# A four-layer graph network on one core: more exact sums in the second edge layer, one-hots by four tiles, node stages written out

### What does this kernel compute?

```
def _L1_gnn_ref(x, edge_attr, edge_index, W_e, b_e, W1, b1, g1, beta1, W2, b2, g2, beta2, eps):
    src, dst = (edge_index[0], edge_index[1])
    msg = jax.nn.relu(x[src] + edge_attr @ W_e + b_e)
    aggr = jax.ops.segment_sum(msg, dst, num_segments=x.shape[0])
    h = (1.0 + eps) * x + aggr
    h = jax.nn.silu(_bn(h @ W1 + b1, g1, beta1))
    h = h @ W2 + b2
    return jax.nn.silu(_bn(h, g2, beta2))
...
x = _layernorm(x + _L0_gnn_ref(x, L0_gnn_weight, src, dst, edge_weight), axis=-1)
x = _layernorm(x + _L1_gnn_ref(x, edge_attr_64, edge_index, ...), axis=-1)
x = _layernorm(x + _L2_gnn_ref(x, edge_attr_4, edge_attr_8, edge_index, ...), axis=-1)   # begins with x0 @ W_up0, x1 @ W_up1
x = _layernorm(x + _L3_gnn_ref(x, src, dst, deg, ...), axis=-1)                           # x @ W_self + mean @ W_neigh + bias
```

### Which lines change?

- L1 edges: every second tile (before: every fourth) is summed as high part and rest, each with its own pair of buffers; the one-hot rows of four tiles are made by one VectorE instruction with broadcast operands, before by four. The one-hots are all fp32r.
- Node stage between L1 and L2: the Silu is done in place on 16 pieces of 512 columns instead of 64 pieces of 128; the norm is written once, in place, instead of twice; the square roots are taken for four blocks at a time; and the three passes over the blocks (back, turn, up) run in one loop of 22 steps, the later ones 5 and 6 blocks behind the first. All loops are unrolled.
- Node stage between L2 and L3: TensorE transposes straight out of the accumulator; ScalarE's copy of it is gone. L3's first weight, bias and beta are loaded at the start of L2's edges, its second weight and gamma during L3's edges; VectorE waits for the first three only. The clearing of the accumulator waits for half of the transposes.

```diff
@@ -210,11 +210,10 @@
         parts = [sb(f"parts{k}", [P, H8, 2 * EA], F32R, s1) for k in range(2)]
         rowT = [sb(f"rowT{k}", [P, 4 * P], F32R, s1) for k in range(4)]
         msg = [sb(f"msg{k}", [P, D], F32, s1) for k in range(4)]
-        oh1 = sb("oh1", [P, H8, P], F32, s1)
-
-        msg_hi = sb("msg_hi", [P, D], F32R, s1)
-        msg_lo = sb("msg_lo", [P, D], F32R, s1)
-        oh1_r = [sb(f"oh1_r{k}", [P, P], F32R, s1) for k in range(2)]
+        oh1 = sb("oh1", [P, H8, P], F32R, s1)
+
+        msg_hi = [sb(f"msg_hi{k}", [P, D], F32R, s1) for k in range(2)]
+        msg_lo = [sb(f"msg_lo{k}", [P, D], F32R, s1) for k in range(2)]
         s1.close()
 
         s1d = ExitStack()
...
@@ -283,8 +282,9 @@
         ef_rows = acc[:, 11776:11776 + P]
         early = Mlp(acc[:, 9344:10112], acc[:, 10112:11776])
         late = Mlp(wbuf[:, 0:768], wbuf[:, 2048:3712])
-        w3 = wbuf[:, 0:4096].rearrange("p (k n) -> p k n", k=8)
-        bias3, gamma3, beta3 = (wbuf[:, 4096 + D * k:4096 + D * (k + 1)] for k in range(3))
+        w_self = wbuf[:, 2048:4096].rearrange("p (k n) -> p k n", k=4)
+        w_neigh = wbuf[:, 0:2048].rearrange("p (k n) -> p k n", k=4)
+        bias3, gamma3, beta3 = wbuf[:, 5120:5632], wbuf[:, 4096:4608], wbuf[:, 6656:7168]
 
         own = acc[:, NT * D:2 * NT * D].rearrange("p (n d) -> p n d", d=D)
         acc2 = acc[:, :].rearrange("p (n d) -> p n d", d=2 * D)
...
-                for s in range(2):
-                    n = i * 2 + s
-                    sp.wait_ge(sem("L1_ub"), n + 1)
-                    gate(sp)
-                    sp.dma_start(table[1][bass.ds(n * P, P), :], gath[s][:, :]).then_inc(sem(f"L1_st{s}"), 16)
-
-            turns(sp, NT // 2, up)
+            for n in range(NT):
+                sp.wait_ge(sem("L1_ub"), n + 1)
+                sp.dma_start(table[1][n * P:n * P + P, :], gath[n % 2][:, :]).then_inc(sem(f"L1_st{n % 2}"), 16)
 
...
@@ -429,23 +424,19 @@
             for H in range(HALVES0, HALVES):
                 store_hidden(H)
             sp.wait_ge(sem("mlp_st"), 64 * HALVES)
+            load(w_self, a["w3"].rearrange("(k p) n -> p k n", p=P)[:, 0:4, :], "s_dense")
+            load(bias3, a["bias"], "s_dense")
+            load(beta3, a["beta"], "s_dense")
             with sp.Fori(1, TURNS - 1) as i:
                 stack2(i)
             stack2(TURNS - 1)
 
-
-            def nodes3(i):
-                for s in range(2):
-                    n = i * 2 + s
-                    sp.wait_ge(sem("x_norm"), 2 * NT + n + 1)
-                    gate(sp)
-                    sp.dma_start(table[2][bass.ds(n * P, P), :], x_res[:, bass.ds(n, 1), :]).then_inc(sem("L2_st"), 16)
-
-            turns(sp, NT // 2, nodes3)
-            sp.wait_ge(sem("L2_mm"), NT)
-            load(w3, a["w3"].rearrange("(k p) n -> p k n", p=P), "s_dense")
-            for k, name in enumerate(("bias", "gamma", "beta")):
-                load((bias3, gamma3, beta3)[k], a[name], "s_dense")
+            for n in range(NT):
+                sp.wait_ge(sem("x_norm"), 2 * NT + n + 1)
+                sp.dma_start(table[2][n * P:n * P + P, :], x_res[:, n, :]).then_inc(sem("L2_st"), 16)
+            sp.wait_ge(sem("L3_seg"), 4 * U)
+            load(w_neigh, a["w3"].rearrange("(k p) n -> p k n", p=P)[:, 4:8, :], "s_dense")
+            load(gamma3, a["gamma"], "s_dense")
 
             for n in range(NT):
...
@@ -545,12 +536,13 @@
             onehot2(TURNS - 1, U - 2)
             onehot2(TURNS - 1, U - 1)
 
-            pool.wait_ge(sem("L2_hs"), 1)
+            pool.wait_ge(sem("L2_acc"), NG)
             pool.memset(seen[:, :, :].bitcast(F32), 0.0).then_inc(sem("s_az"), 1)
-            pool.wait_ge(sem("L2_hs"), NT)
+            pool.wait_ge(sem("L2_ntr"), NT // 2)
             pool.memset(acc[:, 0:NT * D], 0.0).then_inc(sem("s_az"), 1)
             gather(3, table[2], "L2_st", 16 * NT, "seg")
 
+            pool.wait_ge(sem("s_dense"), 16 * 8)
             for n in range(NT):
                 pool.wait_ge(sem("L3_t"), n + 1)
                 t = t3[n % 2]
...
@@ -733,9 +725,9 @@
                 turn, j, T = at_t
                 k = j % 4
                 act.wait_ge(sem("L1_add"), T + 1)
-                if k == 3:
+                if k % 2:
                     wait(act, sem("L1_seg"), T - 3)
-                nc.scalar.activation(msg_hi[:, :] if k == 3 else msg[k][:, :], msg[k][:, :], ACT.Relu).then_inc(sem("L1_relu"), 1)
+                nc.scalar.activation(msg_hi[k // 2][:, :] if k % 2 else msg[k][:, :], msg[k][:, :], ACT.Relu).then_inc(sem("L1_relu"), 1)
 
             def high1(i, hh):
                 at_h = ahead(i, hh, 2, TURNS)
...
@@ -823,42 +815,35 @@
             nc.scalar.activation(bstd[:, 0:4], bmv[:, 0:4, 1], ACT.Sqrt, bias=eps_ln[:, :]).then_inc(sem("L1_bstd"), 1)
             act.wait_ge(sem("L1_bn"), 2)
 
-            def act1(i):
-                for s in range(2):
-                    n = i * 2 + s
-
-                    wait(act, sem("L1_btr"), n - 1)
-                    for g in range(4):
-                        ins = nc.scalar.activation(gath[2 + s][:, P * g:P * g + P], hT[:, g, bass.ds(n * P, P)], ACT.Silu,
-                                                   bias=bshift[:, g:g + 1], scale=bscale[:, g:g + 1])
-                    ins.then_inc(sem("L1_sT"), 1)
-
-            turns(act, NT // 2, act1)
-
-            act.wait_ge(sem("L1_mv"), 1)
-            nc.scalar.activation(nstd[:, :], nmv[:, :, 1], ACT.Sqrt, bias=eps_ln[:, :]).then_inc(sem("L1_std"), 1)
-
-            def keep1(i, ss):
-                at_n = ahead(i, ss, 2, NT // 2)
-                if at_n is None:
-                    return
-                _, s, n = at_n
+            def silu2(piece):
+                c, g = divmod(piece, 4)
+                at = hT[:, g, c * 512:c * 512 + 512]
+                nc.scalar.activation(at, at, ACT.Silu, bias=bshift[:, g:g + 1], scale=bscale[:, g:g + 1]).then_inc(sem("L1_sT"), 1)
+
+            def root1(c):
+                act.wait_ge(sem("L1_mv"), 4 * c + 4)
+                nc.scalar.activation(nstd[:, 4 * c:4 * c + 4], nmv[:, 4 * c:4 * c + 4, 1], ACT.Sqrt, bias=eps_ln[:, :])\
+                    .then_inc(sem("L1_std"), 1)
+
+            def keep1(n):
                 act.wait_ge(sem("L1_utr"), n + 1)
                 wait(act, sem("L1_umm"), n - 1)
-                nc.scalar.activation(gath[6 + s][:, :], bank[2 + s][:, :], ACT.Copy).then_inc(sem("L1_uT"), 1)
-
-            keep1(0, 0)
-
-            def up1(i):
-                for s in range(2):
-                    n = i * 2 + s
-                    keep1(i, s + 1)
-                    act.wait_ge(sem("L1_umm"), n + 1)
-
-                    wait(act, sem(f"L1_st{s}"), i * 16)
-                    nc.scalar.activation(gath[s][:, :], bank[4 + s][:, :], ACT.Copy, scale=P ** -0.5).then_inc(sem("L1_ub"), 1)
-
-            turns(act, NT // 2, up1)
+                nc.scalar.activation(gath[6 + n % 2][:, :], bank[2 + n % 2][:, :], ACT.Copy).then_inc(sem("L1_uT"), 1)
+
+            def up1(n):
+                act.wait_ge(sem("L1_umm"), n + 1)
+                wait(act, sem(f"L1_st{n % 2}"), n // 2 * 16)
+                nc.scalar.activation(gath[n % 2][:, :], bank[4 + n % 2][:, :], ACT.Copy, scale=P ** -0.5).then_inc(sem("L1_ub"), 1)
+
+            for piece in range(16):
+                silu2(piece)
+            for n in range(4, NT + 6):
+                if n % 4 == 0 and n <= NT:
+                    root1(n // 4 - 1)
+                if 5 <= n < NT + 5:
+                    keep1(n - 5)
+                if n >= 6:
+                    up1(n - 6)
 
 
...
@@ -908,39 +893,19 @@
             turns(act, TURNS, edges2)
 
 
-            def copy2(i, ss):
-                at_n = ahead(i, ss, 2, NT // 2)
-                if at_n is None:
-                    return
-                _, s, n = at_n
-                act.wait_ge(sem("L2_acc"), NG)
-                wait(act, sem("L2_ntr"), n - 1)
-                nc.scalar.activation(dn[s][:, :, :], acc2[:, bass.ds(n, 1), :], ACT.Copy).then_inc(sem("L2_hs"), 1)
-
-            def turned2n(i, ss):
-                at_n = ahead(i, ss, 2, NT // 2)
-                if at_n is None:
-                    return
-                _, s, n = at_n
+            def turned2n(n):
+                s = n % 2
                 act.wait_ge(sem("L2_ntr"), n + 1)
                 wait(act, sem("L2_mm"), n - 1)
                 for b in range(2):
                     nc.scalar.activation(dnT[s][:, 4 * b:4 * b + 4, :], bank[2 * s + b][:, :], ACT.Copy).then_inc(sem("L2_nT"), 1)
 
-            copy2(0, 0)
-            copy2(0, 1)
-            turned2n(0, 0)
-            copy2(0, 2)
-            turned2n(0, 1)
-
-            def nodes2(i):
-                for s in range(2):
-                    n = i * 2 + s
-                    copy2(i, s + 3)
-                    turned2n(i, s + 2)
-                    root(2, n, s)
-
-            turns(act, NT // 2, nodes2, last=2)
```

(212 more changed lines are left out.)

### What did one profiled run look like?

One profiled execution on the slowest core, in us unless ns is written; L12 is line 12 of the kernel. 1 busy time (PEld: TensorE's weight loads), 2 busy tenths in 40 slices (PEclk: granted clock), 3 DMA queues, 4 the chain that ended last, 5 costly groups with the idle time before them and its releaser, 6 DMA issues.

```text
span 2712.4 us, 49621 instructions
## 1 busy us (share of the span) xinstructions
PE 2373.4 (87%) x9340; PEld 1414.7 (52%) x9340; DVE 2041.9 (75%) x5269; ACT 1299.8 (48%) x3440; POOL 1645.9 (61%) x1731
## 2 busy tenths in 40 slices
PE   1977729999939999989997899999999977999987
PEld 0466614444426666644444677777777773333333
DVE  7599928878779999962105599999999965666648
ACT  1488823333246666551325677777777650101005
POOL 4777777777757666630002577777777616777742
PEclk9999959999969999999997899999999998999999
DMA  9422248888857777760000544544445326777751
GB/s 315 117 61 60 66 151 283 287 288 289 270 168 221 217 217 218 216 116 0 0 0 29 163 146 146 153 142 145 147 147 151 113 77 214 203 204 204 204 113 63
DMA packets 222538, 428.77 MB, mean 158 GB/s; under 512 B 100368, under 2 KB 102032, under 8 KB 222352
## 3 DMA queue, kind: packets, MB, share of 16 engines
q0 software_dynamic: 99072, 308.37, 39.0%
q1 hardware_dynamic: 117184, 109.56, 12.9%
q10 hardware_dynamic: 6224, 10.20, 1.1%
HBM read 363.65 MB, written 62.13 MB: 157 GB/s over the span
## 4 chain that ended last, share of the span: by engine, by line
PE 39%; DVE 20%; issue 11%; DMA 7%; DVEq 4%; ACT 2%; POOL 2%; SPq 0%; POOLq 0%; ACTq 0%
PE bank L1112 8%; PE bank L1118 6%; DMA gath<-nodes,idx 5%; PE bank L1211 4%; PE bank L1198 4%; PE bank L1179 3%; DVE dot L1718 3%; DVE acc L1746 3%; DVE dot L1713 3%; PE bank L1089 2%; DVE msg L1612 2%; DVE prod L1723 2%; PE bank L1292 1%; PE bank L1153 1%; PE bank L1354 1%
## 5 line engine op out<-in xcount | busy, mean ns | idle before, releaser
L495 POOL DMA_INDIRECT gath<-nodes,idx x576 | 563.4, 978 | 232.2 <-issue 133.0
L535 POOL DMA_INDIRECT gath<-nodes,idx x288 | 294.4, 1022 | 214.2 <-PE bank L1296 83.0
L891 ACT ACTIVATE scaled<-wbuf,slot 128x128 f32<-128x128 f32 x1152 | 364.2, 387 | 0.4 <-POOL wbuf L524 0.4
L482 POOL DMA_INDIRECT slots_by_dst<-stage_d,drow x256 | 274.3, 1072 | 115.0 <-issue 74.4
L1118 PE MATMUL bank<-gath,wbuf 128*128 128x512 f32 x576 | 295.6, 619 | 51.5 <-DVE wbuf L1511 27.0
L495 POOL DMA_INDIRECT gath<-projected,idx x272 | 261.4, 961 | 85.6 <-issue 61.2
L1294 PEld LDWEIGHTS bank<-prod,scaled 128*128 128x128 f32 x1728 | 238.4, 192 | 138.8 <-issue 138.8
L1292 PE MATMUL bank<-prod,scaled 128*128 128x512 f32 x576 | 294.6, 593 | 0.0
L1112 PE MATMUL bank<-gath,small 128*128 128x512 f32 x544 | 263.4, 602 | 10.6 <-DVE small L1508 4.4
L1528 DVE TENSOR_TENSOR acc<-acc,bank 128x512 f32 x272 | 186.8, 687 | 94.4 <-PE bank L1112 80.8
L1294 PE MATMUL bank<-prod,scaled 128*128 128x128 f32 x1728 | 239.7, 275 | 0.0
(11 more groups left out here) (244 smaller groups left out, 4902.9 us busy)
## 6 DMA issues: line engine op xcount, KB each, us to landing
acc<-slots_by_dst SPq DMA_DIRECT2D x70, 320.0 KB, 4.7
last_parts<-hidden SPq DMA_DIRECT2D x36, 512.0 KB, 3.9
gath<-nodes,idx POOLq DMA_INDIRECT x864, 3.6
slots_by_dst<-pad_d SPq DMA_DIRECT2D x1, 11520.0 KB, 35.2
hidden<-last_hi SPq DMA_DIRECT2D x72, 128.0 KB
hidden<-last_lo SPq DMA_DIRECT2D x72, 128.0 KB
stage_d<-in_edge_attr SPq DMA_DIRECT2D x32, 256.0 KB
nodes<-gath SPq DMA_DIRECT2D x32, 256.0 KB, 2.0
```

The lines of the kernel that those rows point to most:

```text
L482: pool.indirect_dma_start(slots_d, bass.IndirectOffsetOnAxis(ap=drow[:, h, k:k + 1], axis=0), stage_d[:, h, k, :], None).then_inc(sem(f"s_ ...
L495: pool.indirect_dma_start(gath[k][:, :], None, source, bass.IndirectOffsetOnAxis(ap=idx[:, h, k:k + 1], axis=0))\
L535: pool.indirect_dma_start(gath[k][:, :], None, table[1], bass.IndirectOffsetOnAxis(ap=idx[:, h, k:k + 1], axis=0))\
L891: nc.scalar.activation(scaled[j % 4][:, m, :], oh2[:, k, :], ACT.Copy, scale=y[:, m:m + 1])\
```

### How long did it take before?

| what | value |
|---|---|
| median of 3 runs | 2715.5 us (2712.83 to 2715.62) |
| the profiled execution | 2714.32 us, span 2712.4 us |
| TensorE busy | 2373.4 us (87%) |
| VectorE busy | 2041.9 us (75%) |
| ScalarE busy | 1299.8 us (48%) |
| GpSimd busy | 1645.9 us (61%) |
| 900 to 1000 us (L1's edges): TensorE, VectorE, ScalarE, GpSimd | 98.37, 96.13, 60.43, 69.33 us of 100 |
| 2000 to 2100 us (L2's edges): the same | 99.74, 99.07, 71.36, 74.75 us of 100 |

### What happened to the run time?

Run time went up by 1.9%.

| kernel | median | ratio to the kernel before, 95% interval |
|---|---|---|
| before | 2715.56 us (2712.83 to 2717.15, 4 runs) | 1 |
| changed | 2767.03 us (2765.31 to 2769.31, 4 runs) | 1.0192 (1.0177 to 1.0207) |

What follows compares the result with a forecast made beforehand. It took VectorE, level with TensorE, to bound the edge layer, a VectorE-TensorE loop the node stage and the gather queue layer 3. 38 + 25 - 10 = +53 us gave about 2768 us, range 2738 to 2802.

Steps and rivals of the forecast that it cites:

- +38 us in the edge layer L1: Second edge layer: VectorE's passes go from 5.35 to 5.75 us per four tiles, plus a wait; +30 to +45 us.
- +25 us in the node stage behind it: Between layers 1 and 2: VectorE and TensorE wait for each other in a loop over eleven nodes; likely +25 us net.
- -10 us at L3: Layer 3 no longer waits 17.7 us for weights and beta; bound by the gather queue, one copy latency gone; -10 us.
- a wait at 0.2 us: Second edge layer: the rest of each four's second tile follows its add by 1.20 us, add and Relu take about 1.40.
- The range that it gave the stage: Node stage between layers 1 and 2: net +13 to +40 us.
- a copy latency in the node stage ahead of it: Before layer 3: one copy latency gone, counted within layer 3's -10 us beside the ninth gather's 8.54 us hold.
- strongest way to the other side: TensorE sets the edge layer, VectorE's passes hide: -29 us; node stage overlaps, -10; layer 3, -10: 2667 us; faster 0.10.

### Why was the prediction right, and where its terms were off?

**The result.** The changed kernel takes 2767.0 us against 2715.6, ratio 1.0192. The prediction was 2768 us, slower, from +38 us in the edge layer L1, +25 us in the node stage behind it and -10 us at L3. The traces show +42.6, +26.2 and -9.5, and five smaller terms of -0.3 to -2.2 us, 7.4 us in all, of which it had at most the -2.2 of the node stage ahead of L3. That the total came within 1 us is in part luck: the edge layer lost 4.6 us more than the sum had, and small terms that it left out gave as much back.

**The main cause: VectorE was given more of the edge layer's work while it was already as full as TensorE.** A rest is the VectorE pass that makes the low part of a message for a tile that is summed in two parts. The change gave every second tile one instead of every fourth, and joined four one-hots in one instruction. The prediction counted passes from start to start: a full pass 0.60 us, a one-tile one-hot 0.20, so the joined one-hots save 0.20 and the second rest adds 0.60. The joined one-hot indeed took 0.60 us. Over the whole layer VectorE was busy for 5.33 us per four tiles before and for 5.82 us after: +0.49 against +0.40 counted (a pass with a gap behind it counts 0.68 us here and not 0.60). Its idle time grew from 0.32 to 0.42 us. The prediction also put a wait at 0.2 us, of a rest that follows its add too closely. It is there but smaller: 0.18 us in the timeline of this layer, 7.9 us of idle time before all rests, or 0.11 per four tiles. Together that is 0.59 us, seventy-two times, the 42.6 us. With the edge layer of before put back and all else left changed, the kernel took 2721.6 us, about 42 below the changed one. With one rest of two taken away and the joined one-hots kept, it fell by 44 us, although TensorE then had one fp32 sum more to do per four tiles (0.86 us in place of 0.46, counted from the starts). So the saving on TensorE bought nothing, and the second rest cost the layer.

The Trainium skill, page "Perfetto Trace Analysis", section "Per-instruction lifecycle: what the profiler-reported window actually captures", says that a VectorE instruction's reported time runs until its write is acknowledged. The trace agrees: passes of 0.68 us start 0.60 us apart. In the kernel before, the durations of VectorE's groups from 900 to 1100 us add up to 226.7 us of 200; the starts give the sum that fits.

The Trainium skill, page "VectorE: DVE Perf Modes", section "The perf-mode tier table (the rule you actually need)", gives fp32 `tensor_scalar` in SBUF twice the rate of `tensor_tensor`. The trace agrees in direction: of five 128x512 `tensor_scalar` norms in a row each lets the next start after 0.46 us (2.34 us for all five, 0.52 for one), a `tensor_tensor` of that size after 0.60. The one-hots went from the first kind to the second: joining four saved 0.20 us of 0.80, where a pass at 0.46 would have saved 0.34 (an estimate; no run tried it).

**The node stage: a loop through an in-order queue.** The prediction read it from the order of the code: VectorE ends block n with the norm of block n-5; TensorE turns that block, makes the up products of block n-6 and only then transposes block n+1, for which VectorE waits. It priced a block at 2.2 us of VectorE plus 2.0 or 3.8 us of TensorE by the clock, 4.2 to 6.0 us. The trace shows 5.50 us a block, 2.2 of VectorE and 3.3 of TensorE's part, between its two prices, so the mechanism and the price of a block held. The range that it gave the stage does not all follow from them: eleven blocks at 4.2 to 6.0 us against 3.0 make +13 to +33 us and not +40. With TensorE's transposes of block n+1 issued ahead of the other two and nothing else changed, a block took 2.33 us, the stage 56.0 us instead of 86.5, and the kernel was 25 to 28 us faster by its timed runs. The unfavourable order cost twice: the waits themselves, and a granted clock of 0.62 in the stage (mostly 1.2 GHz, after waits of 2 us in every block) against 0.93 where the same work stood closer together. The Trainium skill says, page "Perfetto Trace Analysis", section "Matmul Optimizations", that matmuls should run back to back because the engine scales its power by its use. The trace agrees: 0.62 with a wait in every block, 0.93 without most of them. How the 30.6 us divide between waits and clock was not measured apart. An estimate from rows: TensorE's part of a block took 3.6 us at 1.2 GHz and 2.0 us at 2.4 GHz, so at full clock the old order would cost about 4.2 us a block, and some 14 us of the 30.6 are the clock's.

**L3.** The wait of 17.7 us for weights and beta was in the way of VectorE, but L3 is paced by the gathers that GpSimd issues every 1.25 us, and these had been held for 8.5 us only (8.54 us ahead of the ninth). The prediction took about 8.5 for this and the rest for a copy latency in the node stage ahead of it. L3 gave 9.5 us and that stage 2.2. Loading early in the kernel before, and nothing else, shortened L3 by the same 9.4 us in the trace, and the timed runs by 6 to 7.

**The terms that were off.**
- The edge layer per four tiles: 5.55 us was read from the middle of the layer, and so was VectorE's 96%; over the whole layer they are 5.65 us and 94%. The difference after against before was forecast at +0.4 to +0.6 and came at +0.59, the upper end; the sum took 38 us for a term that measured 42.6.
- TensorE's need per four tiles was put at 5.35 us ahead of the run that took one rest of two away. There TensorE was busy for 99% of the layer and four tiles took 5.62 us, so that the kernel fell by 44 us and not by 55. The prediction named as its strongest way to the other side a TensorE-bound layer that gains 29 us from the 0.40 saved per four tiles. Such a gain needs VectorE to keep pace, and the passes did not hide behind one another.
- Left out: 1.9 us in the small network, 1.5 us in L2's edges, 1.5 us ahead of L1's edges. The last is within the scatter of traces: that part, which nothing changed, took 791.4 to 794.3 us in the six of them. L2's edges are shorter in all four kernels with the rewritten node stages (649.6 to 650.1 us) than in the two with the old ones (651.1 and 651.4); why is open.

### What carries over to other kernels?

Where two engines are both near full (here 98% and 96% in the middle of the layer), work moved from one to the other can cost at least what it adds there, whatever it saves on the first; here 0.40 us by count cost 0.59. Count starts, not durations, on the engine that receives. When stages are merged into one software-pipelined loop, follow one block through each engine's fixed order and ask which instruction of block n+1 stands behind one that waits for block n; issuing the producer of the next block first gave back 30.6 us of the stage here. And a long wait is worth about as much as the queue that paces the stage was held by it: VectorE waited 17.7 us, the gather queue was held for 8.5, and the stage gained 9.4.

### What did the runs show of the hardware?

Clearing the accumulator on GpSimd stops one VectorE instruction for nearly as long as it runs, and moving the clear to another place in the node stage did not change that. After the change, VectorE's and GpSimd's timelines:

```profile
2259.96 5.31 DVE L1516 TENSOR_SCALAR x_res<-wbuf,mv,rstd 128x512 f32 x1
```

```profile
2258.07 6.93 POOL L542 MEMSET acc<- 128x8192 f32 x1 [15.04 <-PE bank L1267]
```

The norm, 0.55 us elsewhere, ended at 2265.27 us, 0.27 us behind the end of the clear; before the change a norm beside the clear took 5.60 us. Only this norm was held: the four VectorE instructions that started between 2258.11 and 2259.65, during the same clear, took as long as at other blocks (the first, of 128x384, 0.56 us). The Trainium skill, page "SBUF — State Buffer", section "SBUF: two separate sides", describes a port pair that VectorE and GpSimd lock against each other for a whole instruction; this case's trace agrees. TensorE then stood idle for 3.08 us, until VectorE had worked off what stood behind this norm, and its next products ran at a granted clock of 0.51 (2265.3 to 2269.5 us), which is 1.2 GHz: sixteen of them took 3.76 us where they had taken 1.95.
